# Delta rule: sums moved by two queues with reciprocals first, the norm's shift added ahead of the recurrence, the output stage's end split with GpSimd and reordered

**Trace summary.** How to read it: one execution, slowest core, us unless ns; L and a number is a source line. 1 busy time by engine, 2 the same in 40 slices (tenths; PEclk the granted TensorE clock), 3 DMA queues, 4 the chain that set the end, 5 groups by cost and what they waited for, 6 DMA issues and landing times. The chain is left out here.

```text
span 3267.6 us, 31317 instructions
## 1 busy us (share of the span) xinstructions
PE 2741.4 (84%) x9943; PEld 1369.4 (42%) x9955; DVE 1853.4 (57%) x3430; ACT 1411.7 (43%) x2167; POOL 936.2 (29%) x691
## 2 busy tenths in 40 slices
PE   3389989999999899999889966885999999469607
PEld 1244445555555544444345552452333333047503
DVE  7886222222222565565555569115777777489786
ACT  2134431111111266666545510342777877436504
POOL 0056640000000000000133400305999999400005
PEclk7599999999999899999979979896999999689658
DMA  2021210000000185455300040111000000100001
GB/s 57 14 58 54 65 39 0 0 0 0 0 0 0 62 164 148 140 144 148 94 1 1 1 106 0 57 50 54 1 1 1 10 1 1 36 2 1 1 0 33
DMA packets 107444, 125.96 MB, mean 39 GB/s; under 512 B 22283, under 2 KB 60300, under 8 KB 107052
## 3 DMA queue, kind: packets, MB, share of 16 engines
q1 hardware_dynamic: 105260, 120.13, 13.6%
q0 software_dynamic: 2048, 4.20, 0.4%
HBM read 108.55 MB, written 14.16 MB: 38 GB/s over the span
## 5 line engine op out<-in xcount | busy, mean ns | idle before, releaser
L2576 PE MATMUL dots_x<-all_xt,delta_wE 128*128 128x512 f32 x768 | 366.7, 613 | 3.7 <-DVE dots_g L2671 2.3
L2561 POOL TENSOR_TENSOR dots_pr<-dots_g 128x512 f32<-128x512 f32 (+2 forms) x96 | 305.6, 3206 | 41.4 <-DVE dots_g L2671 33.7
L1097 DVE SCALAR_TENSOR_TENSOR attn_sim<-attn_sc,attn_mask 128x512 f32<-128x512 f32 (+3 forms) x256 | 125.8, 491 | 316.9 <-PE attn_sc L1023 313.8
L1034 PE MATMUL attn_op<-attn_sim,attn_v 128*128 128x512 f32 (+3 forms) x768 | 295.0, 486 | 0.0
L1023 PE MATMUL attn_sc<-attn_q,attn_xb 128*128 128x512 f32 (+3 forms) x768 | 295.0, 486 | 0.0
L1392 DVE TENSOR_TENSOR grp_h<-grp_sq,grp_cb 128x512 f32<-128x512 f32 x256 | 176.5, 692 | 207.8 <-ACT grp_sq L1279 191.0
L1219 PE MATMUL grp_po<-grp_h,grp_down 128*128 128x512 f32 x512 | 262.8, 595 | 1.0 <-DVE grp_h L1392 1.0
L1211 PE MATMUL grp_ph<-all_xt,grp_up 128*128 128x512 f32 x512 | 262.8, 595 | 0.0
L2668 DVE TENSOR_TENSOR dots_m<-dots_x,dots_sg 128x512 f32<-128x512 f32 x256 | 173.8, 689 | 137.9 <-PE dots_x L2576 131.6
L605 POOL TENSOR_TENSOR mix_h<-mix_r,mix_cb 128x512 f32<-128x512 f32 x128 | 174.0, 1367 | 259.2 <-DMA mix_cb<-top_weights 153.9
L1273 ACT ACTIVATE grp_r<-grp_ph 128x512 f32<-128x512 f32 x272 | 162.4, 597 | 174.8 <-PE grp_ph L1211 173.1
(11 more groups left out here) (644 smaller groups left out, 4853.4 us busy)
## 6 DMA issues: line engine op xcount, KB each, us to landing
grp_cb<-grp_combine SPq DMA_DIRECT2D x512, 128.0 KB, 3.1
mix_cb<-top_weights SPq DMA_DIRECT2D x64, 256.0 KB, 3.2
cap_xs<-cap_zero SPq DMA_DIRECT2D x7, 320.0 KB, 5.7
experts_xe<-cap_xs SPq DMA_DIRECT2D x7, 320.0 KB, 3.3
all_x<-in_L_attn_x_dram SPq DMA_DIRECT2D x4, 512.0 KB, 5.1
cap_w<-in_L_ffn_W_dram SPq DMA_DIRECT2D x1, 2048.0 KB, 8.7
cap_ys<-experts_yo SPq DMA_DIRECT2D x8, 256.0 KB, 2.3
delta_h<-all_xn SPq DMA_DIRECT2D x1, 2048.0 KB
```

What stands on the lines that cost most here:

```text
L1034: ins = nc.tensor.matmul(op[half][:, n0 - half * GROUP:n0 - half * GROUP + w], v[:, par, m], sim[:, par, k, 0:w], start=False, stop=False)
L2561: nc.gpsimd.tensor_tensor(slot[w % SLOTS][:, at:at + n], a_, b_, ALU.mult).then_inc(pool_ready, 1)
L2576: nc.tensor.matmul(bank(n, sh)[:], wE[:, 1 - k % 2, a, sh], XTj[:, k // 2, par::2], start=True, stop=True).then_inc(u_mm, 1)
```

**Starting point.**

| what | us |
|---|---|
| time, median of 3 (lowest, highest) | 3266.62 (3262.68, 3268.52) |
| profiled execution, its own time | 3269.28 |
| its span in the trace | 3267.6 |
| mean granted TensorE clock | 0.91 |

**Computes.**

```python
# _L3_attn_ref(h = _layernorm(x), W_qkvb, W_o, ln_g, ln_b)
hk = _mul_roll_repeat(jnp.concatenate([relu(hk), relu(-hk)], -1))   # hq the same
hk = hk / hk.sum(-1, keepdims=True)
hq = hq / hq.sum(-1, keepdims=True)
...
def step(W, inp):                       # scan over s = 4 (the batch axis of x)
    q_t, k_t, v_t, b_t = inp
    v_old = jnp.einsum('bhd,bhdv->bhv', k_t, W)
    W = W + jnp.einsum('bhd,bhv->bhdv', k_t, b_t * (v_t - v_old))
    return W, jnp.einsum('bhd,bhdv->bhv', q_t, W)
...
out = SCALE * out / (denominator + EPS)
x1 = h + jnp.einsum('sbi,oi->sbo', layer_out, W_o)
y = (x1 - mu) / jnp.sqrt(var + LN_EPS) * ln_g + ln_b
# program: x = x + y ; the next layer reads _layernorm(x) and its gate logits
```

**Change tried.** The order of `dots` moves is changed: for each parity the sums of products go first, the norms after them, and the norms in `ev` have their reciprocals taken on VectorE ahead of the move (in four pieces between the steps of the second parity for the first, straight from PSUM for the second). The second parity's sixteen transfers are issued half by the SyncE queue and half by the ScalarE queue. The load of `gb` and `gw` and the addition of `ln_b` to `X` go to the end of stage "dots". GpSimd does `add_back` of groups 0 to 3; the steps of ScalarE and VectorE at the end of "out" are reordered.

```diff
@@ stage "dots" @@
+        gb = s.sb("gb", [P, 2, C])
+        gw = s.sb("gw", [P, E3])
+            QUARTERS = [(2 * NCH * NU + ACT_AFTER) // 3 + 4 + 2 * i for i in range(GROUP // P)]
...
+            def move_dots(queue, par, jj, g_):
+                src, dst = places(par, jj, g_)
+                queue.dma_start(dst[:, 8 * g_:8 * (g_ + 1)].rearrange("p r n -> p (r n)"), src[:, 0:2].rearrange("p b n -> p (b n)")).then_inc(moved, 16)
+            def move_norms(queue, par, jj, g_):
+                src, dst = places(par, jj, g_)
+                queue.dma_start(dst[:, NORM + S * g_:NORM + S * (g_ + 1)].rearrange("p r n -> p (r n)"), src[:, 2]).then_inc(moved, 16)
@@ ScalarE @@
-                        for k in range(3):
+                        for k in range(2 if par else 3):
                             nc.scalar.activation(ev[:, k], sums[k][:], ACT.Copy).then_inc(ev_ready, 1)
...
                     sums_out(1)
+                    act.wait_ge(ev_ready, 5)
+                    for jj in range(JJ):
+                        move_dots(nc.scalar, 1, jj, 1)
+                    act.wait_ge(norm_ready, 5)
+                    for jj in range(JJ):
+                        move_norms(nc.scalar, 1, jj, 1)
@@ SyncE @@
-                    for par in range(2):
-                        sp.wait_ge(ev_ready, 3 * (par + 1))
-                        ... (dots and norms of each block in turn, all on this queue)
+                    for k, a in enumerate((ln_g, ln_b)):
+                        sp.dma_start(gb[:, k], ...).then_inc(v_in, 16)
+                    sp.dma_start(gw[:], next_gate_w).then_inc(v_in, 16)
+                    sp.wait_ge(ev_ready, 3)
+                    ... move_dots(sp, 0, jj, g_) for all
+                    sp.wait_ge(norm_ready, 4)
+                    ... move_norms(sp, 0, jj, g_) for all
+                    sp.wait_ge(ev_ready, 5)
+                    for jj in range(JJ):
+                        move_dots(sp, 1, jj, 0)
+                    sp.wait_ge(norm_ready, 5)
+                    for jj in range(JJ):
+                        move_norms(sp, 1, jj, 0)
                     sp.wait_ge(moved, 2 * 16 * 4 * JJ)
@@ VectorE @@
+                        if n in QUARTERS:
+                            dve.wait_ge(ev_ready, 3)
+                            quarter = ev[:, 2, QUARTERS.index(n) * P:(QUARTERS.index(n) + 1) * P]
+                            nc.vector.reciprocal(quarter, quarter).then_inc(norm_ready, 1)
+                    dve.wait_ge(unit_mm, 2 * NCH * NU)
+                    dve.wait_ge(moved, 16 * 4 * JJ)
+                    nc.vector.reciprocal(ev[:, 2], sums[2][:]).then_inc(norm_ready, 1)
+                    dve.wait_ge(v_in, 48)
+                    tt(X[:], X[:], gb[:, 1].unsqueeze(1).to_broadcast([P, NT, C]), ALU.add)
@@ stage "alg", VectorE @@
-                    rows_ = dots[:, NORM:ROWS]
-                    c.link(nc.vector.reciprocal(rows_, rows_))
@@ stage "out" @@
+            BY_POOL, BESIDE = 4, 5
-                @block.sync   (loads of gb and gw)
+                @block.gpsimd
+                def _(pool):
+                    tt = nc.gpsimd.tensor_tensor
+                    for j in range(BY_POOL):
+                        pool.wait_ge(n_ready, S * (j + 1))
+                        n_, x_ = XN[:, j::JT], X[:, j::JT]
+                        tt(n_, n_, gb[:, 0].unsqueeze(1).to_broadcast([P, S, C]), ALU.mult).then_inc(scaled, 1)
+                        pool.wait_ge(scaled, j + 1)
+                        tt(x_, x_, n_, ALU.add).then_inc(pool_added, 1)
@@ ScalarE @@
                         if j == JT - 1 and t == 2:
-                            normalise(0)
-                            normalise(1)
+                            for k in range(BESIDE):
+                                normalise(k)
...
-                    for j in range(2, EARLY):
+                    for j in range(BESIDE, EARLY):
                         normalise(j)
                     deviation2(0)
-                    deviation(EARLY, JT, 1)
                     normalise2(0)
                     normalise2(1)
+                    deviation2(1)
+                    normalise2(2)
+                    normalise2(3)
+                    deviation(EARLY, JT, 1)
+                    take_turn(0)
+                    take_turn(1)
                     normalise(EARLY)
                     normalise(EARLY + 1)
-                    take_turn(0)
-                    take_turn(1)
-                    for pair in range(1, JT // 2):
-                        deviation2(pair)
-                        normalise2(2 * pair)
-                        normalise2(2 * pair + 1)
-                        take_turn(2 * pair)
-                        take_turn(2 * pair + 1)
+                    deviation2(2)
+                    take_turn(2)
+                    normalise2(4)
+                    normalise2(5)
+                    take_turn(3)
+                    deviation2(3)
+                    take_turn(4)
+                    normalise2(6)
+                    take_turn(5)
+                    normalise2(7)
+                    take_turn(6)
+                    take_turn(7)
@@ VectorE @@
-                    dve.wait_ge(v_in, 48)
-                    c.link(tt(X[:], X[:], gb[:, 1].unsqueeze(1).to_broadcast([P, NT, C]), ALU.add))
...
-                    add_back(0)
-                    add_back(1)
+                    dve.wait_ge(pool_added, 2)
                     statistics(0, X, away2, spread2, spread2_ready)
+                    add_back(4)
+                    reciprocals2(0)
+                    dve.wait_ge(pool_added, 4)
+                    statistics(2, X, away2, spread2, spread2_ready)
                     finish(JT - 1)
+                    reciprocals2(1)
                     dve.wait_ge(x_done, JT)
                     statistics(EARLY, XN, away, spread, spread_ready)
-                    reciprocals2(0)
-                    add_back(2)
-                    add_back(3)
+                    add_back(5)
                     reciprocals(EARLY, JT, 1)
-                    statistics(2, X, away2, spread2, spread2_ready)
-                    add_back(4)
-                    reciprocals2(1)
-                    add_back(5)
                     statistics(4, X, away2, spread2, spread2_ready)
```

More of the change, by code:

```diff
@@ L2498, in delta_rule @@
         XTj = XT[:].rearrange("p (t j n) -> p t j n", t=S, j=JT)
+        E3 = next_gate_w.shape[1]
+        gb = s.sb("gb", [P, 2, C])
+        gw = s.sb("gw", [P, E3])
+        v_in = s.sem("v_in")
         with Stage(nc, "dots") as s1:
@@ L2526, in delta_rule, with places @@
                 "u_mm", "sg_ready", "m_ready", "g_ready", "pool_ready", "dve_ready", "unit_ready", "unit_mm", "ev_ready", "moved"))
+            norm_ready = s1.sem("norm_ready")
+            QUARTERS = [(2 * NCH * NU + ACT_AFTER) // 3 + 4 + 2 * i for i in range(GROUP // P)]
             def bank(n, sh):
                 return xb[(SHIFTS * n + sh) % XB]
+            def places(par, jj, g_):
+                return ev[jj * Q32 + g_ * NH:jj * Q32 + (g_ + 1) * NH], dots[(2 * jj + par) * NH:(2 * jj + par + 1) * NH]
+            def move_dots(queue, par, jj, g_):
[4 more added lines that the diff above has]
+                queue.dma_start(dst[:, NORM + S * g_:NORM + S * (g_ + 1)].rearrange("p r n -> p (r n)"), src[:, 2]).then_inc(moved, 16)
             def factors(I, pos, piece):
@@ L2640, in _ @@
                     sums_out(1)
+                    act.wait_ge(ev_ready, 5)
[4 more added lines that the diff above has]
+                        move_norms(nc.scalar, 1, jj, 1)
                 @block.sync
                 def _(sp):
-                    for par in range(2):
-                        sp.wait_ge(ev_ready, 3 * (par + 1))
[L2646 to L2651, removed]
+                    for k, a in enumerate((ln_g, ln_b)):
+                        sp.dma_start(gb[:, k], a.rearrange("(a c) -> a c", a=1).to_broadcast([P, C])).then_inc(v_in, 16)
+                    sp.dma_start(gw[:], next_gate_w).then_inc(v_in, 16)
+                    sp.wait_ge(ev_ready, 3)
+                    for jj in range(JJ):
+                        for g_ in range(2):
+                            move_dots(sp, 0, jj, g_)
+                    sp.wait_ge(norm_ready, 4)
+                    for jj in range(JJ):
+                        for g_ in range(2):
+                            move_norms(sp, 0, jj, g_)
+                    sp.wait_ge(ev_ready, 5)
+                    for jj in range(JJ):
+                        move_dots(sp, 1, jj, 0)
+                    sp.wait_ge(norm_ready, 5)
+                    for jj in range(JJ):
+                        move_norms(sp, 1, jj, 0)
                     sp.wait_ge(moved, 2 * 16 * 4 * JJ)
@@ L2818, in delta_rule @@
             lT = s1.sb("lT", [P, 2, HD // P, P])
-            gb = s1.sb("gb", [P, 2, C])
-            E3 = next_gate_w.shape[1]
-            gw = s1.sb("gw", [P, E3])
```

(4 more changed lines are left out.)

**After the run.** The kernel needs nearly the same time, 0.49% less.

The changed kernel takes 3250.85 us (median of five, 3241.67 to 3254.59) against 3266.62 (3262.65 to 3268.52): a ratio of 0.9951, 95% interval 0.9938 to 0.9963, or 16 us off. The forecast was 3243 us, within 3237 to 3251; the median lies 0.15 us inside the top of the range, and two of the five runs (3253.83 and 3254.59) lie above it. The profiled execution has a span of 3252.1 us.

What follows compares the result with a forecast made beforehand. In three stretches one behind the other on the path, something other than TensorE's work sets the end, so savings come off the total: 12.0 - 0.5 + 4.2 + 8 = 23.7 us, so 3243 us, range 3237 to 3251.

Steps and rivals of the forecast that it cites:

- Join of the two stages: End of "dots" to start of "alg": reciprocal taken early, two queues issuing, "alg" starting near 2828.2 without a reciprocal; 12.0 us off.
- The fear that both queues share one issue rate: Transfers before "alg": only the reciprocal's 6.55 us and a little would go, giving 3248 us; no separate chance given.
- Four small reciprocals in the middle of the products: Middle of "dots": four reciprocals of 0.8 us each fall into VectorE's slack; 0.5 us given back.
- Start of the output stage: Start of "out": 4.60 us wait for small loads and 4.42 us shift go, later values following a little behind; 4.2 us off.
- End of the output stage: End of "out": GpSimd's four groups done near 3054.5, ScalarE nearly always busy, its last copy some 8 us sooner.
- The strongest way to the other side: Feature loop of "dots": inserted reciprocals and later release of banks and queues cost TensorE clock, 30 us, giving 3273; no separate chance.

**Why the forecast's range held and its sum was 8 us too large.**

The range held by luck: the median lies 0.15 us inside it, while the runs spread over 13 us, and the summed savings were 8 us too large, 6 of them in the shared end. The main cause of the measured 16 us is the path between the end of the sums and the output stage, not the shared end. Ahead of the recurrence VectorE's first product comes 9.8 us sooner after the sums are read out (10.76 us for 20.53). Of this 6.6 is the reciprocal, taken on half the columns during the transfers: with it put back alone the product came at 17.35. Another 2.6 is the second queue: with one queue it came at 13.37. Most of the rest is that the first transfer waits for the copies of two banks instead of three, so that it is issued 1.12 us after the read-out began, not 1.60. At the start of the output stage another 4.7 us went, of which the combining behind it gave back 0.6.

Point by point:

- **Join of the two stages, 12.0 us forecast, 9.8 measured.** The mechanism was right and the mis-sized term is the landing. The forecast took the 2.33 us between the last issue and the stage's start from the kernel before, with one queue. With two queues it was 4.2 (and the issues ended 6.6 us after the read-out began, where the forecast had 5.9), as the transfers landed 3.5 to 4.2 us after their issue instead of 2.0 to 2.3. With one queue, and VectorE as busy as before, they landed in 2.0 to 2.4. The Trainium skill, page "DMA: Bandwidth & Descriptors", section "Issuing engines are not separate DMA queues", says that transfers from several engines run on the same 16 DMA engines and interleave, and that only the sequencer's issue time is saved; the runs agree: 4.5 us of issue were saved, and 1.9 of them came back as later landing. The fear that both queues share one issue rate did not come true: eight issues on each took 5.5 us side by side, sixteen on one queue 10.0.
- **Four small reciprocals in the middle of the products, 0.5 us forecast.** They took 0.94 us each, and the stretch between the read-outs was 265.5 us against 264.8 before. In five further kernels that have them it was 264.6 to 265.4, so no cost can be told from noise.
- **Start of the output stage, 4.2 us forecast, 4.1 measured (4.7 at the start less 0.6 in the combining), by a partly wrong reason.** The forecast added up a wait of 4.60 us for small loads and a shift of 4.42 as both removed, bounded by the arrival of the values. The bound gave the right number. But with the addition put back alone, the first product started 4.46 us after the stage's first instruction, against 4.39: moving the addition brought nothing, loading its operand earlier brought all.
- **End of the output stage, 8 us forecast, 2.0 measured (47.1 to 45.1 us).** This step failed: GpSimd was to take over the product and addition of four groups beside VectorE at no cost to it. The forecast took GpSimd's two operations at 1.37 us each, from rows of another stage (11.0 us for all eight, which took 14.3), and left VectorE's durations as they were. In the run, VectorE's three products and three adds beside GpSimd took 11.25 us for 7.23, and three tiny operations 3.4 for 0.5: 6.9 us of delay on VectorE, against 5.8 us of work taken off it. With the four groups done by VectorE in the same new order its adds and tiny operations were back at 3.73 and 0.17 and the end took 43.4 us; with them left out, 39.4. So the new order is worth 3.7 us, a free helper would have made it 7.7 at most, and this one made it 2.0.

The exclusion could be read in the trace of the kernel before. GpSimd's product of 1536 columns took 3.47 us beside VectorE's operations that read PSUM, and 5.55 (the second of the two operations in the row of 6.78) when VectorE's product from SBUF ran beside it:

```profile
2765.66 3.47 POOL L2561 TENSOR_TENSOR all_xn<-dots_g 128x1536 f32<-128x1536 f32 x1
...
2773.75 6.78 POOL L2561 TENSOR_TENSOR all_xn<-dots_g 128x512 f32<-128x512 f32 x2
2774.39 2.80 DVE L2682 TENSOR_TENSOR dots_pr<-dots_g 128x2048 f32<-128x2048 f32 x1
```

The Trainium skill, page "SBUF — State Buffer", section "SBUF: two separate sides", calls the pair of ports that VectorE and GpSimd share an exclusive lock, which a VectorE operation with two SBUF inputs contends for against a GpSimd operation that reads SBUF, the loser waiting for the whole instruction. The traces agree: VectorE's adds and GpSimd's operations took turns, 2.23 us (6.69 / 3) for an add of 1.22 and 2.12 to 2.25 for a GpSimd operation of 1.30; an operation on eight elements a partition took 1.25 and ended with GpSimd's of 1.30; and the statistics with one input kept 1.63 us.

The strongest way to the other side, that the inserted reciprocals break the feature loop and TensorE loses clock, did not come: the granted clock was 0.97 in the feature stage and 0.91 over the span, before and after.

Two things stay open. After the gates the traces run on for 179.5 us before and 179.2 with the old end put back, and for 177.4 to 178.0 in all kernels with the new order, so that some 1.6 us more go with it. The clock has a part in it: in all eight traces TensorE's matmuls of the next stage begin 111.3 to 111.6 us after the gates with the granted clock at 0.50 (1.2 GHz), and it rises to 1.00 (2.4 GHz) at 117.5 us with the old order and at 114.3 to 116.4 with the new one. How much of the 1.6 us that makes was not tried. And the first read-out itself lies between 2550.9 and 2559.5 us in eight traces whose work up to there is the same, which is two thirds of the 13 us over which the times spread. This goes with the clock as well: the granted clock had been 0.50 for 341 us in all before the two earliest read-outs, for 348 to 358 before the next five and for 365 before the latest, and among the five runs of the changed kernel the shortest has a mean granted clock of 0.915, the longest 0.909. Why the clock differs is not known.

**What to carry to other kernels.**

Before giving elementwise work to GpSimd, ask what VectorE does in those same microseconds: if it reads two SBUF tensors, both took turns here, even tiny VectorE operations waited for a whole GpSimd one (1.25 us for 0.17), and the sum of the work is what counted. When something leaves the path, look for what the engine would have waited for anyway; here the early load was the gain and the moved addition only seemed to be. A second issuing queue took off 4.5 us of issue time, of which 1.9 came back as later landing.

**What the runs showed of the hardware that was not expected.**

- VectorE and GpSimd operations with two SBUF inputs exclude each other in whole instructions: 6.69 us for 3.74 and 1.25 for 0.17 on VectorE, 2.25 for 1.30 on GpSimd, and 7.67 for 4.36 with 10.90 for 6.71 in the run where the long addition met GpSimd's products.
- Sixteen small transfers issued by two queues landed after 3.5 to 4.2 us, by one after 2.0 to 2.4. In slices of half a microsecond the DMA engines' busy share was 0.7 or more in ten of the eleven slices of the transfers with two queues, and 0.2 to 0.6 with one before.
- With two queues the stage that waits for the transfers began its work 2.7 us after their last packet had ended, with one queue 1.2 us after: the later landing lies behind the packets.
